# First attention batch fully transposed and split ahead of the engines' meeting, scaled by Pool; the last out-projection signals per tile

## What was changed

Four blocks instead of two are transposed, copied and split in `prep_*` part 7, through four banks; the two transposes of them behind the meeting are left out of the schedule. The rows are scaled by Pool instead of VectorE. Two of VectorE's subtractions for QW[3] move from part 6 to part 5. The last out-projection (batch 7, d = 7) signals `s_po` behind each of its four tiles, and ScalarE's copy of tile k waits for tile k alone.

```diff
                     t = pe.matmul(PS[bank][:, :], YL[u][:, c], OH[:, d, :], start=False, stop=d == 7, ...)
-                t.then_inc(s_po, 1)
+                    if b == NB - 1 and d == 7 or k == 3:
+                        t.then_inc(s_po, 1)
...
             def out(b, k):
-                act.wait_ge(s_po, 8 * b + 8)
+                act.wait_ge(s_po, 8 * b + 8 + (k if b == NB - 1 else 0))
...
                 bank_of["normal", b, d] = bank
-                if b or d >= 2:
+                if b:
                     at(t + third, "normal", b, d)
                     at(t + third + 1, "normal_low", b, d)
...
-        BK = (0, 5)
+        BK = (0, 5, 4, 1)
...
             if part == 7:                                   # prep_tensor
                 pe.wait_ge(a_xs, 4)
                 pe.wait_ge(a_pd, 15)
-                for d in range(2):
+                for d in range(4):
+                    if d == 3:
+                        pe.wait_ge(a_pd, 18)
                     for k in range(4):
-                        t = pe.transpose(PS[BK[d % 2]][...], X0B[:, k, 128 * d:128 * d + 128], idn[:, :])
+                        t = pe.transpose(PS[BK[d]][...], X0B[:, k, 128 * d:128 * d + 128], idn[:, :])
                     t.then_inc(a_tr, 1)
...
             if part == 7:                                   # prep_scalar
-                for d in range(2):
+                for d in range(4):
                     act.wait_ge(a_tr, d + 1)
-                    act.copy(RH[:, d, :], PS[BK[d % 2]][:, :]).then_inc(a_rh, 1)
+                    act.copy(RH[:, d, :], PS[BK[d]][:, :]).then_inc(a_rh, 1)
...
             if part == 5:                                   # prep_vector
-                dve.wait_ge(a_st[1], 32)
-                for k in range(4):
-                    dve.tensor_scalar(X0B[:, k, :], X0B[:, k, :], MEAN[:, k:k + 1], RMS[:, k:k + 1],
-                                      ALU.subtract, ALU.mult).then_inc(a_xs, 1)
                 for k in range(4):
                     dve.wait_ge(a_pa, 10 + k // 2 * 2)
                     low(VW[1][:, k, :], values_weights(k), L1C[:, k:k + 1], VW[0][:, k, :])
-            if part == 6:
-                for k in range(4):
+            if part in (5, 6):
+                for k in range(2 * part - 10, 2 * part - 8):
                     dve.wait_ge(a_pa, k + 5)
                     low(QW[3][:, k, :], SWk[:, k, :], L1C[:, k:k + 1], QW[2][:, k, :])
             if part == 7:
                 dve.wait_ge(a_pd, 19)
-                for d in range(2):
+                for d in range(4):
                     dve.wait_ge(a_rh, d + 1)
-                    dve.tensor_tensor(RL[:, d, :], PS[BK[d % 2]][:, :], f32(RH[:, d, :]), ALU.subtract).then_inc(a_rl, 1)
+                    dve.tensor_tensor(RL[:, d, :], PS[BK[d]][:, :], f32(RH[:, d, :]), ALU.subtract).then_inc(a_rl, 1)
...
         def prep_pool(pool):
+            pool.wait_ge(a_st[1], 32)
+            for k in range(4):
+                pool.tensor_scalar(X0B[:, k, :], X0B[:, k, :], MEAN[:, k:k + 1], RMS[:, k:k + 1],
+                                   ALU.subtract, ALU.mult).then_inc(a_xs, 1)
             pool.wait_ge(a_pp, 3)
             pool.memset(f32(BS[:, :]), 0.0).then_inc(a_fl, 1)
```

More of the change, by code:

```diff
@@ L826, in fast_tensor @@
             prep_tensor(pe, 8)
-            pe.wait_ge(s_po, 8 * NB)
+            pe.wait_ge(s_po, 8 * NB + 3)
         def fast_scalar(act):
@@ L1447, in prep_tensor @@
                 pe.wait_ge(a_pd, 15)
-                for d in range(2):
+                for d in range(4):
+                    if d == 3:
+                        pe.wait_ge(a_pd, 18)
                     for k in range(4):
-                        t = pe.transpose(PS[BK[d % 2]][:, 128 * k:128 * k + 128], X0B[:, k, 128 * d:128 * d + 128], idn[:, :])
+                        t = pe.transpose(PS[BK[d]][:, 128 * k:128 * k + 128], X0B[:, k, 128 * d:128 * d + 128], idn[:, :])
                     t.then_inc(a_tr, 1)
             if part == 8:
-                pe.wait_ge(a_tr, 2)
+                pe.wait_ge(a_tr, 4)
         def values_weights(k):
@@ L1473, in prep_scalar @@
             if part == 7:
-                for d in range(2):
+                for d in range(4):
                     act.wait_ge(a_tr, d + 1)
-                    act.copy(RH[:, d, :], PS[BK[d % 2]][:, :]).then_inc(a_rh, 1)
+                    act.copy(RH[:, d, :], PS[BK[d]][:, :]).then_inc(a_rh, 1)
             if part == 8:
                 act.wait_ge(a_pa, 16)
-                act.wait_ge(a_rh, 2)
+                act.wait_ge(a_rh, 4)
         def prep_vector(dve, part):
@@ L1525, in prep_vector @@
                 dve.wait_ge(a_pd, 23)
-                dve.wait_ge(a_rl, 2)
+                dve.wait_ge(a_rl, 4)
         def prep_pool(pool):
+            pool.wait_ge(a_st[1], 32)
+            for k in range(4):
+                pool.tensor_scalar(X0B[:, k, :], X0B[:, k, :], MEAN[:, k:k + 1], RMS[:, k:k + 1],
+                                   ALU.subtract, ALU.mult).then_inc(a_xs, 1)
             pool.wait_ge(a_pp, 3)
@@ L1588, in attn_tensor @@
                     for k in range(4):
-                        t = pe.transpose(p[:, 128 * k:128 * k + 128], (XB if a else X0B)[:, k, c], idn[:, :])
+                        t = pe.transpose(p[:, 128 * k:128 * k + 128], XB[:, k, c], idn[:, :])
                     t.then_inc(a_tr, 1)
```

## What the kernel has to compute

```python
x = L0_attn_x                                   # 8 x 512 x 512, float32
xn = layernorm(x)
s = state_space(xn, W_in, conv_w, conv_b, W_x, A_log, dt_bias, out_W, D)   # projections, conv, scan over 512 steps,
                                                # y * silu(z), then y @ out_W.T
h = rmsnorm(xn, ln1_w)                          # rows for attention
attn = softmax_causal(q(h) k(h)^T / sqrt(32)) v(h) @ Wo.T      # 16 heads of 32
mod = 0.1 * tanh(attn @ A)
r = rmsnorm(xn, ln2_w)
gate = silu(r @ W_in_base.T + mod * (r @ A) @ B)
ffn = xn + gate * (r @ W_up_base.T) @ W_down.T
out = x + s * silu(ffn)
```

## The kernel as it stood

| what | value |
|---|---|
| device time, median of 3 runs | 2586.34 us |
| the profiled execution's span | 2585.4 us |
| its mean granted TensorE clock | 0.989 |
| TensorE busy | 2487.2 us, 96% |
| VectorE busy | 1382.6 us, 53% |
| ScalarE busy | 1059.4 us, 41% |
| Pool busy | 439.8 us, 17% |
| Pool, one scaling of a 128x512 tile (line 2227), mean of 32 | 2171 ns |
| granted clock, 815 to 830, 830 to 845, 845 to 860, 860 to 875, 875 to 890 us | 0.89, 1.00, 0.90, 0.76, 1.00 |

### Its profile

How to read it: one execution, slowest core, us unless ns; L and a number is a source line. 1 busy time by engine, 2 the same in 40 slices (tenths; PEclk the granted TensorE clock), 3 DMA queues, 4 the chain that set the end, 5 groups by cost and what they waited for, 6 DMA issues and landing times.

```text
span 2585.4 us, 38397 instructions
## 1 busy us (share of the span) xinstructions
PE 2487.2 (96%) x14359; PEld 2002.0 (77%) x14359; DVE 1382.6 (53%) x2876; ACT 1059.4 (41%) x1764; POOL 439.8 (17%) x407
## 2 busy tenths in 40 slices
PE   5899999999999899999999899999999999999998
PEld 4678778778788677777777678888888788888887
DVE  6666667567565578888888852212213422222223
ACT  4444444444544367777777641111112211111111
POOL 0000000000000234444443610000000202222222
PEclk8999999999999999999999999999999999999999
DMA  4000000000003577666566411111113312222212
GB/s 140 17 17 17 33 17 17 33 1 33 17 1 103 162 213 207 188 183 185 155 183 184 153 58 49 49 49 49 49 49 110 135 41 97 96 98 95 97 66 82
DMA packets 106972, 228.12 MB, mean 88 GB/s; under 512 B 14976, under 2 KB 15488, under 8 KB 100624
## 3 DMA queue, kind: packets, MB, share of 16 engines
q1 hardware_dynamic: 106528, 225.34, 27.2%
q10 hardware_dynamic: 256, 0.26, 0.0%
HBM read 149.77 MB, written 75.50 MB: 87 GB/s over the span
## 4 chain that ended last, share of the span: by engine, by line
PE 86%; DVE 6%; ACT 3%; issue 3%; DMA 2%; SPq 0%; POOL 0%; DVEq 0%; POOLq 0%; ACTq 0%
PE PS L72 13%; PE PS L74 13%; PE PS L73 13%; PE PS L2122 4%; PE PS L2123 4%; PE PS L2124 4%; PE PS L1622 3%; PE PS L1641 3%; PE PS L1599 2%; PE PS L708 2%; PE PS L707 2%; PE PS L709 2%; PE PS L1601 2%; PE PS L1600 2%; PE PS L693 1%
## 5 line engine op out<-in xcount | busy, mean ns | idle before, releaser
L2191 DVE TENSOR_TENSOR SG<-SG,PS 128x512 f32<-128x512 f32 x124 | 85.2, 687 | 645.4 <-PE PS L74 643.5
L72 PE MATMUL PS<-FH,GU 128*128 128x512 f32 x992 | 387.4, 390 | 1.4 <-DVE DW L2182 1.4
L74 PE MATMUL PS<-FH,GU 128*128 128x512 f32 x992 | 388.3, 391 | 0.0
L73 PE MATMUL PS<-FL,GU 128*128 128x512 f32 x992 | 387.5, 391 | 0.0
L1807 DVE CUSTOM_DVE_ANT_0 PS<-PS,MK 128x512 f32<-128x512 f32 (+3 forms) x512 | 243.8, 504 | 95.2 <-PE PS L1622 94.0
L2161 ACT ACTIVATE SG<-PS 128x512 f32<-128x512 f32 x124 | 74.0, 597 | 467.3 <-PE PS L2098 467.3
L1744 ACT ACTIVATE PF<-PS 128x512 f32<-128x512 f32 (+1 forms) x384 | 199.6, 526 | 84.8 <-PE PS L1643 82.8
L2227 POOL TENSOR_SCALAR XN<-XT,MEAN,RSTD 128x512 f32<-128x512 f32 x32 | 69.5, 2171 | 943.6 <-DMA M<-m_scratch 943.6
L2164 ACT CAST GH<-SG 128x512 fp32r<-128x512 f32 x124 | 76.9, 620 | 351.7 <-DVE SG L2191 351.7
L72 PE MATMUL PS<-XH,WH 128*128 128x512 f32 x512 | 211.1, 412 | 9.9 <-DVE XL L977 9.9
L72 PEld LDWEIGHTS PS<-FH,GU 128*128 128x128 f32 x992 | 186.4, 188 | 42.5 <-issue 1.8
(11 more groups left out here) (296 smaller groups left out, 5306.1 us busy)
## 6 DMA issues: line engine op xcount, KB each, us to landing
qk_scratch<-QT SPq DMA_DIRECT2D x128, 256.0 KB, 4.6
QS<-qk_scratch SPq DMA_DIRECT2D x96, 256.0 KB, 4.0
KS<-qk_scratch SPq DMA_DIRECT2D x96, 256.0 KB, 3.9
FH<-rh_scratch SPq DMA_DIRECT2D x16, 1024.0 KB, 5.7
FL<-rl_scratch SPq DMA_DIRECT2D x16, 1024.0 KB, 7.9
XF<-in_x_dram SPq DMA_DIRECT2D x32, 256.0 KB, 3.8
s_scratch<-ZS SPq DMA_DIRECT2D x8, 1024.0 KB, 4.4
rh_scratch<-RH SPq DMA_DIRECT2D x8, 1024.0 KB, 9.6
```

The costliest lines, as they stand in the source:

```text
L72: pe.matmul(o, lh(k), xh(k), start=open_ and k == 0, stop=False, skip_group_check=True)
L73: pe.matmul(o, lh(k), xl(k), start=False, stop=False, skip_group_check=True)
L74: last = pe.matmul(o, ll(k), xh(k), start=False, stop=close and k == nk - 1, skip_group_check=True)
```

## A guess before measuring

TensorE was taken to bound the kernel around the change, standing still twice at the engines' meeting. Gains of 0.55 and 3.93 us summed to 4.5, a little more by the clock, giving 2581.7 us, range 2579.5 to 2584.5.

## Timing with the edit

About level: a run takes 0.3% less time than it did.

In its first session the changed kernel took 2578.51 us (median of 6 runs, 2574.75 to 2582.87), the kernel before 2586.54 (6 runs, 2586.32 to 2588.96): ratio 0.997, 95% interval 0.9957 to 0.9983. Two later sessions gave 0.9974 (0.9962 to 0.9985) and 0.9973 (0.9961 to 0.9984). Over all 20 runs the mean is 2578.2 us; over the 51 runs of before that they were compared with it is 2585.5. The change makes the kernel 7.3 us faster, 0.28%. The forecast was 4.6 us and 2581.7 (2579.5 to 2584.5). Runs of one kernel lie further apart than its first three had shown: the 51 of before go from 2582.5 to 2590.7. The 2586.34 of the first three, from which the forecast was counted, lies 0.8 us above their mean.

What follows compares the result with a forecast made beforehand.

Steps and rivals of the forecast that it cites:

- 0.55 + 3.93 = 4.5 us, a little more by the clock: At the engines' meeting: 0.55 us from an earlier meeting plus 3.93 us from the first projection starting at once behind it.
- predicted 0.55: Last out-projection: with a signal per tile only the last copy, some 0.5 us, and the store follow; meeting near 857.1.
- 3.93 us of waiting gone: Behind the meeting: transposed blocks, table load, copy and subtraction no longer delay the first projection, which starts at once.
- ScalarE's table load and its two copies of BS: Behind the meeting: the load stays, now before two 1.9 us copies ending near 862.3; projection ends near 862.6.
- priced at 1.03: Before the last out-projection: eight more transposes take 1.03 us, so that projection ends near 856.05 instead of 855.06.
- 4.8 with a high clock: QT's copy, at 867.10 before, comes 4.5 us earlier, or 4.8 if the clock stays high.
- off the path: Before the meeting: VectorE loses 1.9 us of scaling, gains 1.4 us of subtractions, and ends before the meeting.
- The way to a loss that the prediction named: Last mixing: Pool's 8.7 us scaling slows VectorE, TensorE stalls, relay lengthens under other traffic; eats all 4.5 us, ending at 2587.

## Review

### Why the gain was larger than predicted

**The main cause.** The kernel became 7.3 us faster (mean of 20 runs against 51), where 4.6 were predicted: 2581.7 us, range 2579.5 to 2584.5. 5.07 us of it lie at the meeting of the engines: from the issue of the load of Bw, a weight that is loaded some 16 us ahead of the last out-projection, to the first write of QT the kernel before took 29.74 us and the changed one 24.67, 24.66 and 24.68 in three profiles. Some 2 us more lie at the very start of the program, where the change alters only where VectorE's code stands: the first projection starts at 24.1 us instead of 26.45.

**The step that failed** is the sum of the gain, "0.55 + 3.93 = 4.5 us, a little more by the clock": it put the whole effect at the meeting. It had no term for the start. VectorE stands still there until about 24.6 us for no semaphore, at a fixed place of its program; with two instructions fewer ahead of it, that place lies behind the four subtractions that the first projection needs, and no longer in the middle. Moving four instructions from VectorE's to Pool's program in the arm of the branch that never runs, and nothing else (the shorter arm), brought the start from 26.45 to 24.42 us and the mean 2.0 us down (95%: 4.1 down to 0.5 up); moving four into VectorE's in the changed kernel brought the start from 24.18 to 27.46. The Trainium skill, "Runtime: NRT & Kernel Launch", "Instruction fetch mechanics", has engines fetch their program in blocks of 16 KiB and stall at a taken branch whose target is not loaded. One of the profile's two instruction queues agrees as to the blocks (120 packets, 1.97 MB; the other's 68 packets hold 8.2 KB each on average), and the gaps stand behind the branch; that they are such fetches is not shown by a row.

Two smaller parts add to the miss. The meeting gave 5.07 us and not 4.5 against the one profile of before (4.6 against a profile of the kernel with the shorter arm, which executes the same instructions and took 29.28 us there). And the forecast was counted from 2586.34 us, the median of three runs, which lies 0.8 us above the mean of 51. Without the 2 us of the start the time would have come between 2580 and 2581 us, inside the range.

**The meeting.** The mechanism was the one forecast there: the meeting came 0.58 us earlier (predicted 0.55), the projection began at once behind it (3.93 us of waiting gone, as predicted), and ScalarE's table load and its two copies of BS, a prepared operand of attention, became the next limit. Its sizes were a little off: the eight transposes in front moved the last out-projection by 0.88 us against Bw's load (priced at 1.03), and the whole was forecast as 4.5, or 4.8 with a high clock, where 5.07 were measured, as the clock stayed high and ScalarE's table load started 0.24 us ahead of TensorE's first matmul, not behind it. That load took 1.28 us; the Trainium skill, "ScalarE: Activation LUTs", "What ACT_TABLE_LOAD costs", has 1283 ns for it.

**The parts.** With the four blocks in front and no signal per tile the stretch shrank by 3.59 us, with the signal alone by 2.78, with both by 5.07. The parts overlap by 1.3 us. The clock accounts for that overlap, as far as the rows go: the granted clock from 855 to 870 us was 0.66 before, 1.00 with the blocks alone, 0.89 with the signal alone and 1.00 with both, so each part spares much of the same low clock. Alone, the high clock gave nothing that could be measured: filling TensorE's two stops with 17 useless matmuls in the kernel before kept the clock at 1.00 and brought QT's write 2.61 us forward, but in its one profile 0.2 us were left some 107 us later, and the time did not fall (mean 0.7 us up; ratio 1.0, 0.999 to 1.0009, whose lower end is the 2.6 us). The changed kernel's three profiles were still 4.4 to 5.7 us ahead at the same place. How much of the fill's loss is the fill's own is open, as the low clock there differs between profiles of one kernel.

**Pool's part** had no term of its own in the prediction, which held VectorE to be off the path once Pool scales. That held, and Pool is what makes it so; it is worth 1.09 us: with the scaling back on VectorE TensorE waited 0.86 us for it ahead of the fourth block. The way to a loss that the prediction named, that Pool's 8.8 us of scaling slow the last mixing, was not seen: TensorE was busy all of 815 to 840 us with and without it, and from Bw's load to the last out-projection matmul only the 0.88 us of the eight transposes were added.

**The range** of 5 us was too narrow for what one execution can do: the three runs of before known then lay within 0.14 us; 72 of them spread over 8.7 us, and the changed kernel's 20 over 8.1. In the profiles the low clock comes in other places in each execution. In the second profile of the changed kernel one more low stretch (granted clock 0.73 from 973 to 978 us) left 2.3 of the 5.07 us by 978 us.

What stays open: the changed kernel with four instructions more in VectorE's never-taken arm was only 1.3 us faster than before, though its meeting took the same 24.68 us. Its later start explains 3.3 us of what it lost. In its one profile the rest lies ahead of the meeting, with a granted clock of 0.92 in the first 200 us and 0.95 from 780 to 850 us (0.94 and 1.00 in the first profile of the changed kernel); whether the low clock belongs to the longer arm is not shown.

### What to carry to other kernels

Where engines meet and one of them then needs a chain of another engine's steps, move that chain ahead of the meeting and let the last tiles be drained one by one; here that took 5.07 us out of the meeting, where keeping TensorE's clock high alone gave no measured time. Check the start of two traces for a mark that no edit explains before giving a gain to the edit: moving code can shift where a wait for "issue" falls. And three runs that agree within 0.14 us do not bound the next session: 72 runs of the same kernel spread over 8.7 us.

### What the runs showed of the hardware

- In a program with a branch at its start VectorE had two waits for "issue" behind it, 5.4 to 6.2 us and 0.2 to 3.1 us (ten profiles). The second moved by exactly as many instructions as stood more or fewer in front of it, two or four, also when they are never run; its end stayed at 24.5 to 25.4 us.
- In one profile a gain of 2.61 us from a high clock behind a stop of TensorE was gone some 107 us later: TensorE's wait for the next producer, a relay through DRAM, was 4.2 us instead of 3.0, and the clock was 0.58 and 0.73 from 910 to 920 us, against 1.00 and 0.66.
- 32 matmuls of 16 columns in 3.7 us, with TensorE never idle by the profile, were followed by a stretch at the low clock in some executions and not in others.
